# Cross attention: division, sum and statistics of a batch one turn late, head transposes split, sums and logits on GpSimd

## What was changed

The division of a batch's heads (`heads_divided`) and its row statistics (`row_stats`) run one turn later on VectorE, the first between the inverse roots and the rest of the normalisation, the second behind it. The sum with X goes to GpSimd for all but the last two batches. The mean squares of the coming batch are taken before the copies of kT. TensorE transposes one half of the head outputs before the products of the coming batch, and the other half behind the transposes of q and k. GpSimd makes the logits of batches 0 to 4, by a product and eight halving sums. The doubling of X goes from VectorE to ScalarE.

```diff
 # GpSimd
-            def turn(new, old):
-                if old:
-                    norm_tail(*old, 4)
-
-            staggered(pool, turn)
+            def logit(b):
+                if b == 0:
+                    pool.wait_ge(w5_in, 96)
+                pool.drain()
+                pool.tensor_tensor(F["junk"], X[:, b, :], wr, ALU.mult)
+                pool.drain()
+                n = C // 2
+                while n:
+                    pool.tensor_tensor(F["junk"][:, 0:n], F["junk"][:, 0:n], F["junk"][:, n:2 * n], ALU.add)
+                    pool.drain()
+                    n //= 2
+                pool.tensor_scalar(F["logit"][:, b:b + 1], F["junk"][:, 0:1], br, None, ALU.add).then_inc(S["F_logit"], 1)
+
+            for b in range(B):
+                j, p = divmod(b, 2)
+                if b < B - 2:
+                    pool.wait_ge(S["A_div"], B + b + 1)
+                    pool.tensor_tensor(R[:, p, :], X[:, b, :], crossed(p), ALU.add).then_inc(S["A_x_bias"], 1)
+                norm_tail(j, p, 4)
+                if 0 < b <= EARLY:
+                    logit(b - 1)
+                if b == B - 2:
+                    logit(EARLY)
 # VectorE
-            def normalise_qk(j, p):
+            def mean_squares(j, p):
 
                 dve.wait_ge(S["E_sq"], nth(j, p))
                 dve.tensor_reduce(msq[:, p, :], WK[2][:, p, 0:512].rearrange("p (h d) -> p h d", d=D2), AX.X, ALU.add)
                 dve.drain()
                 dve.tensor_scalar(msq[:, p, :], msq[:, p, :], RMS_EPS, None, ALU.add)
+
+            def inverse_roots(j, p):
                 dve.drain()
                 inv_sqrt(msq[:, p, :], rms[:, p, :], rec[:, p, :])
+
+            def normalise_qk(j, p):
...
-            def residual(j, p):
+            def heads_divided(j, p):
                 dve.wait_ge(S["E_o"], nth(j, p))
                 o = PS[:, 4 * p + 2:4 * p + 4, :].rearrange("p k (h d) -> p (k h) d", d=PAD)
                 dve.reciprocal(rec[:, p, 0:H2], o[:, :, D2])
                 dve.drain()
-                att = WK[3][:, p, H2 * PAD:H2 * PAD + C]
-                dve.tensor_tensor(att.rearrange("p (h d) -> p h d", d=D2), o[:, :, 0:D2],
-                                  rec[:, p, 0:H2].unsqueeze(2).broadcast_to([P, H2, D2]), ALU.mult)
-                dve.drain()
-                r_free(j, p, 4)
-                dve.tensor_tensor(R[:, p, :], X[:, j * 2 + p, :], att, ALU.add)
+                dve.tensor_tensor(crossed(p).rearrange("p (h d) -> p h d", d=D2), o[:, :, 0:D2],
+                                  rec[:, p, 0:H2].unsqueeze(2).broadcast_to([P, H2, D2]), ALU.mult).then_inc(S["A_div"], 1)
+
+            def row_stats(j, p):
+                if j == PAIRS - 1:
+                    dve.drain()
+                    r_free(j, p, 4)
+                    dve.tensor_tensor(R[:, p, :], X[:, j * 2 + p, :], crossed(p), ALU.add)
+                else:
+                    dve.wait_ge(S["A_x_bias"], nth(j, p, before=B))
                 ln_stats(j, p, 4)
...
-            def turn(new, old):
+            def turn(new, old, coming):
+                older = divmod(2 * old[0] + old[1] - 1, 2) if old and old != (0, 0) else None
+                if new and new != (0, 0):
+                    inverse_roots(*new)
+                if older and new:
+                    heads_divided(*older)
                 if new and new != (0, 0):
                     normalise_qk(*new)
-                if new is None:
-                    for b in range(EARLY, B - 1):
-                        logit(b)
-                    diagonals(range(EARLY, B - 1))
+                if older and new:
+                    row_stats(*older)
+                if coming:
+                    mean_squares(*coming)
+                if new:
+                    copy_kT(*new, 0)
+                    copy_kT(*new, 1)
+                    if new == (PAIRS - 1, 1):
+                        heads_divided(*old)
+                        row_stats(*old)
+                else:
                     dve.wait_ge(S["F_got"], 16)
+                    highest(0, EARLY, F["row"])
                     ranks(0, EARLY, F["row"])
                     picks(0, EARLY)
-                if old:
-                    residual(*old)
-                if new:
-                    copy_kT(*new)
-                    b = 2 * new[0] + new[1] - 2
-                    if b == 0:
-                        dve.wait_ge(w5_in, 96)
-                    if 0 <= b < EARLY:
+                    for b in range(EARLY + 1, B - 1):
                         logit(b)
-
-            staggered(dve, turn)
+                    dve.wait_ge(S["F_logit"], B - 1)
+                    diagonals(range(EARLY, B - 1))
+                    heads_divided(*old)
+                    row_stats(*old)
+
+            staggered_ahead(turn)
...
-            dve.tensor_scalar(F["R"], X[:, :, :], 2.0, None, ALU.mult)
 # ScalarE
+            act.wait_ge(normed, 1 + 5 * B)
+            act.activation(F["R"][:, 0:B - 1, :], X[:, 0:B - 1, :], ACT.Copy, scale=2.0)
+            act.wait_ge(normed, 2 + 5 * B)
+            act.activation(F["R"][:, B - 1, :], X[:, B - 1, :], ACT.Copy, scale=2.0)
 # TensorE
-            def transpose_o(j, p):
-                for i in range(2):
-                    pe.wait_ge(S["E_oT_sb"], nth(j, p, 2, i + 1))
-                    for g in range(4):
-                        last = pe.transpose(bank(p, 2 + i)[:, g * P:(g + 1) * P], OT(p)[:, (4 * i + g) * P:(4 * i + g + 1) * P], ident)
-                last.then_inc(S["E_o"], 1)
+            def transpose_o(j, p, i):
+                pe.wait_ge(S["E_oT_sb"], nth(j, p, 2, i + 1))
+                for g in range(4):
+                    last = pe.transpose(bank(p, 2 + i)[:, g * P:(g + 1) * P], OT(p)[:, (4 * i + g) * P:(4 * i + g + 1) * P], ident)
+                if i:
+                    last.then_inc(S["E_o"], 1)
...
                 if old:
-                    transpose_o(*old)
+                    transpose_o(*old, 0)
                 if coming:
+                    if old:
+                        pe.wait_ge(S["E_oT_sb"], nth(*old, 2, 2))
                     context_keys(*coming)
                     cross_queries(*coming)
                 if new:
                     transpose_qk(*new)
+                if old:
+                    transpose_o(*old, 1)
```

More of the change, by code:

```diff
@@ L451, in cross_in, with crossed @@
             return PS[:, 6 + k, :] if (j, p) == (0, 0) else bank(p, k)
+        def crossed(p):
+            return WK[3][:, p, H2 * PAD:H2 * PAD + C]
         def VP(p):
@@ L1253, in _ @@
                 if b == B - 1:
+                    mean_squares(0, 0)
+                    inverse_roots(0, 0)
                     normalise_qk(0, 0)
@@ L1263, in residual, with copy_kT @@
                 dve.drain()
-                att = WK[3][:, p, H2 * PAD:H2 * PAD + C]
-                dve.tensor_tensor(att.rearrange("p (h d) -> p h d", d=D2), o[:, :, 0:D2],
-                                  rec[:, p, 0:H2].unsqueeze(2).broadcast_to([P, H2, D2]), ALU.mult)
-                dve.drain()
-                r_free(j, p, 4)
-                dve.tensor_tensor(R[:, p, :], X[:, j * 2 + p, :], att, ALU.add)
+                dve.tensor_tensor(crossed(p).rearrange("p (h d) -> p h d", d=D2), o[:, :, 0:D2],
[7 more added lines that the diff above has]
+                    dve.wait_ge(S["A_x_bias"], nth(j, p, before=B))
                 ln_stats(j, p, 4)
-            def copy_kT(j, p):
-                for i in range(2):
-                    dve.wait_ge(S["E_kT"], nth(j, p, 2, i + 1))
-                    dve.tensor_copy(ET(p, 2 + i), bank(p, 2 + i).bitcast(BF16)).then_inc(S["E_kT_sb"], 1)
+            def copy_kT(j, p, i):
+                dve.wait_ge(S["E_kT"], nth(j, p, 2, i + 1))
+                dve.tensor_copy(ET(p, 2 + i), bank(p, 2 + i).bitcast(BF16)).then_inc(S["E_kT_sb"], 1)
             def logit(b):
                 dve.wait_ge(normed, 2 + 4 * B + b + 1)
-                dve.tensor_tensor_reduce(F["junk"], X[:, b, :], wr, 1.0, 0.0, ALU.mult, ALU.add, F["raw"][:, b:b + 1])
+                dve.tensor_tensor_reduce(F["tmp"][:, 0:2, :].rearrange("p b n -> p (b n)"), X[:, b, :], wr, 1.0, 0.0, ALU.mult, ALU.add, F["raw"][:, b:b + 1])
                 dve.drain()
@@ L1287, in diagonals, with highest @@
                 last.then_inc(S["F_diag"], 1)
+            def highest(lo, hi, row):
+                dve.tensor_reduce(F["max"][:, lo:hi], row, AX.X, ALU.max)
             def ranks(lo, hi, row):
-                dve.tensor_reduce(F["max"][:, lo:hi], row, AX.X, ALU.max)
                 for b in range(lo, hi):
@@ L1314, in picks @@
                 dve.tensor_tensor(F["e"][:, at], F["logit"][:, at], F["max"][:, at], ALU.subtract).then_inc(S["F_rank"], 1)
-            def turn(new, old):
+            def turn(new, old, coming):
[4 more added lines that the diff above has]
+                    heads_divided(*older)
                 if new and new != (0, 0):
                     normalise_qk(*new)
```

(24 more changed lines are left out.)

## What the kernel has to compute

```python
def _L1_xattn_ref(x, context, Wq, Wk, Wv):       # 32 heads of 8 channels
    q, k_raw, v_raw = x @ Wq.T, context @ Wk.T, context @ Wv.T
    ...
    q, k = _rmsnorm(q), _rmsnorm(k)              # over the 8 channels of a head
    attn = jax.nn.softmax(jnp.einsum('bhnd,bhmd->bhnm', q, k) * scale, axis=-1)
    return jnp.einsum('bhnm,bhmd->bhnd', attn, v) ...
x = _layernorm(x + _L1_xattn_ref(x, ctx_2048, Wq, Wk, Wv), axis=-1)

def _L1_ffn_ref(x, Wr, br, W1, b1, W2, b2):
    logits = (x @ Wr + br)[..., 0]
    weights, idx = jax.lax.top_k(logits, 16)     # 16 of 128 tokens a batch
    h = jax.nn.gelu(fx @ W1 + b1, approximate=False)
    out_l = h @ W2 + b2
    ...
    return x.at[bidx, tokens].add(xw)
```

## Where the time went without the edit

| what | value |
|---|---|
| time, median of 3 runs | 652.02 us (651.77 to 652.04) |
| the profiled execution: its own time, its span | 651.26 us, 649.5 us |
| busy over the span: PE, DVE, ACT, POOL | 87%, 70%, 39%, 48% |
| one turn of cross attention, 557.70 to 569.00 us (11.30 us): PE, DVE, ACT, POOL busy | 10.14, 9.88, 8.13, 2.12 us |
| the last such turn, 592.00 to 603.30 us: PE, DVE, ACT, POOL busy | 8.28, 9.61, 7.77, 2.05 us |
| last turn and top-k, 603.30 to 623.40 us (20.10 us): PE, DVE, ACT, POOL busy | 14.65, 18.02, 5.30, 4.09 us |

### One profiled run, no edit

How to read it: one execution, slowest core, us unless ns; L and a number is a source line. 1 busy time by engine, 2 the same in 40 slices (tenths; PEclk the granted TensorE clock), 3 DMA queues, 4 the chain that set the end, 5 groups by cost and what they waited for, 6 DMA issues and landing times.

```text
span 649.5 us, 11405 instructions
## 1 busy us (share of the span) xinstructions
PE 565.1 (87%) x4043; PEld 456.5 (70%) x4043; DVE 455.4 (70%) x982; ACT 251.2 (39%) x736; POOL 313.6 (48%) x387
## 2 busy tenths in 40 slices
PE   1799979885889899998789999999999889988782
PEld 0687758774788566665778898898898577766672
DVE  4999999999874732221777777776754468888846
ACT  3323323323323333332042532542443468676420
POOL 0135566676633077765376767767755122121201
PEclk9999989996879999999799999999999999999867
DMA  7200000253002233502100001400000000000001
GB/s 269 62 20 18 17 17 17 45 219 130 9 26 82 111 105 118 200 26 89 33 18 16 2 17 50 179 1 2 0 2 1 9 10 19 10 10 18 2 1 66
DMA packets 15177, 33.19 MB, mean 51 GB/s; under 512 B 2609, under 2 KB 11601, under 8 KB 14225
## 3 DMA queue, kind: packets, MB, share of 16 engines
q1 hardware_dynamic: 12768, 25.91, 11.9%
q0 software_dynamic: 2208, 6.03, 3.0%
q10 hardware_dynamic: 144, 0.52, 0.3%
HBM read 27.32 MB, written 5.14 MB: 50 GB/s over the span
## 4 chain that ended last, share of the span: by engine, by line
PE 37%; issue 26%; POOL 11%; DVE 11%; POOLq 8%; ACT 3%; DMA 2%; DVEq 2%; SPq 0%; ACTq 0%
PE PS L2044 7%; PE PS L2002 6%; PE PS L1912 4%; PE PS L2018 3%; POOL WK L306 3%; PE PS L1763 2%; POOLq L584 2%; POOL shift L571 2%; POOLq L589 2%; PE PS L1933 2%; POOL X L548 2%; PE PS L2028 1%; ACT WK L1575 1%; PE PS L1931 1%; PE PS L2037 1%
## 5 line engine op out<-in xcount | busy, mean ns | idle before, releaser
L1382 ACT ACTIVATE WK<-PS 128x256 f32<-128x256 f32 (+4 forms) x158 | 65.0, 450 | 75.2 <-PE PS L2028 14.3
L2002 PEld LDWEIGHTS PS<-XT,big 128*128 128x128 f32 x512 | 61.3, 197 | 9.6 <-DVE WK L1210 6.2
L2002 PE MATMUL PS<-XT,big 128*128 128x128 f32 x512 | 65.5, 283 | 2.6 <-DVE WK L1183 2.1
L1575 ACT ACTIVATE WK<-PS,nmx 128x64 f32<-128x64 f32 (+1 forms) x128 | 41.5, 353 | 64.3 <-DVE nmx L1218 64.3
L2044 PE MATMUL PS<-big,WK 128*128 128x256 f32 x256 | 56.7, 380 | 0.7 <-ACT WK L1382 0.7
L2044 PEld LDWEIGHTS PS<-big,WK 128*128 128x128 f32 x256 | 48.1, 190 | 7.7 <-ACT WK L1382 1.5
L544 POOL TENSOR_TENSOR ve<-mv,const 128x1 f32<-128x1 f32 x16 | 3.0, 190 | 102.8 <-DVE mv L743 102.8
L306 POOL TENSOR_TENSOR WK<-down 128x320 f32<-128x320 f32 x32 | 22.0, 720 | 61.8 <-DVE WK L812 61.8
L689 POOL TENSOR_TENSOR WK<-WK 128x512 f32<-128x512 f32 x32 | 41.2, 1287 | 19.0 <-DVE WK L1210 19.0
L1210 DVE TENSOR_TENSOR WK<-PS,const 64x512 f32<-64x512 f32 x64 | 44.1, 688 | 0.9
L1720 PE MATMUL PS<-WK,const 128*128 128x256 f32 x192 | 42.6, 380 | 0.3 <-DVE WK L857 0.2
(11 more groups left out here) (316 smaller groups left out, 1393.3 us busy)
## 6 DMA issues: line engine op xcount, KB each, us to landing
gu_w<-in_gu_w SPq DMA_DIRECT2D x1, 3528.0 KB, 11.3
WK<-taps_dram SPq DMA_DIRECT2D x16, 128.0 KB, 2.9
WK<-in_expert_down_w SPq DMA_DIRECT2D x1, 2048.0 KB, 7.7
big<-in_wq SPq DMA_DIRECT2D x1, 2048.0 KB, 7.7
big<-in_wo SPq DMA_DIRECT2D x1, 2048.0 KB, 7.8
signs<-back_dram SPq DMA_DIRECT2D x8, 256.0 KB, 2.8
down<-in_ctxE SPq DMA_DIRECT2D x1, 1536.0 KB, 12.0
x_dram<-X SPq DMA_DIRECT2D x8, 128.0 KB, 1.7
```

The costliest lines, as they stand in the source:

```text
L1382: return act.activation(dst, src, ACT.Copy)
L1575: last = act.activation(weights(i)[:, n * w:(n + 1) * w], PS[:, k, n * w:(n + 1) * w], ACT.Exp, bias=nmx[:, b % 2, h:h + 1], scale=D1 ** - ...
L2002: last = pe.matmul(item_ps(2 + i)[:, n * T:(n + 1) * T], wq[:, k, c:c + D1], XT[:, b % 2, k, :], start=(k == 0), stop=(k == KC - 1))
```

## On the chip

Change in run time: +0.45%.

The change makes the kernel slower. The medians of 6 runs each are 654.96 us after and 651.96 us before (three of those before are the ones ahead); the ratio of the runs is 1.0045, with a 95% interval of 1.0033 to 1.0056. The profiled execution after took 655.62 us, 4.36 us more than that of before, so the profiles show somewhat more than the medians.

What follows compares the result with a forecast made beforehand. Stage turns were taken as bound by VectorE and a TensorE-ScalarE loop, the loop setting the turn afterwards. Savings 2.6 + 0.5 + 0.5 - 0.8 = 2.8 us took 652 us to 649.2 us, range 647.2 to 651.2 us.

Steps and rivals of the forecast that it cites:

- A turn is held by two chains, and TensorE's loop shrinks to about 10.85 us: Stage turns of 11.38 us: VectorE and the TensorE-ScalarE loop both shorten; the loop sets the turn, 2.6 us less in five.
- Taking the sum and the logits from VectorE leaves it 10.3 to 10.8 us a turn: VectorE's turn: sheds the sum, about 0.5 us, in every turn and a logit, about 0.6 us, in four.
- GpSimd has room, 5 us on top of 2.1 in 11: GpSimd's turn: sum and logit of ten dependent small operations add an estimated 5 us to 2.1; it has 11.
- a logit of 8 us or more: GpSimd's turns: strongest way to a slower kernel, late sums, statistics and diagonals, some 5 us; slower by over 0.2%: 0.09.
- The end of the stage loses about 0.8 us: Stage end: copies of kT wait for transposes, no longer hidden behind the division, delaying the last statistics by about 0.8 us.
- The doubling moved to ScalarE gives 0.5 us: Stage end: the 1.22 us doubling leaves VectorE's stream but had hidden part of a wait, so 0.5 us is won.
- The gain itself: The stage's turns: 2.6 us less in five turns plus 0.5 us in the turn without a coming batch.
- the turn without a coming batch: Stage turn hanging on VectorE alone, which TensorE awaits for 1.31 us; claimed to give another 0.5 us.

## Afterwards

### Why the prediction was wrong

The forecast was 2.8 us less, 649.2 us; the kernel took 3.0 us more. Point by point:

- **A turn is held by two chains, and TensorE's loop shrinks to about 10.85 us.** About right as the length of the loop: where GpSimd made no logit, turns took 10.66, 10.94 and 10.47 us. But the forecast took a turn of 11.38 us for each of five, and turns in which VectorE had made no logit had taken 10.87 and 10.86 already, so there was little to win in them.
- **Taking the sum and the logits from VectorE leaves it 10.3 to 10.8 us a turn.** This is the step that failed first. It priced the work that left VectorE and took the time of the rest as unchanged, whatever GpSimd did beside it. VectorE needed 11.6 to 12.05 us a turn in the four turns in which GpSimd made a logit. The eight operations of the inverse roots took 3.42 us beside GpSimd's product and halving sums instead of 2.43, and the casts 1.40 instead of 1.03, as GpSimd's sum with X was pushed onto them. That is 1.36 us lost for 0.64 us moved. With the eight halving sums left out, and nothing else (so that the logit is not computed), the kernel took 650.58 us, 0.76% under the changed kernel; with the logits made by VectorE again, 652.13 us; and the kernel before with nothing but these logits moved to GpSimd slowed from 652.32 us (its median in that series) to 653.63 us. The logits on GpSimd are the main cause of the slowdown: against making them on VectorE they cost the changed kernel 0.51%, or 3.3 us, while the whole slowdown is 3.0 us.
- **GpSimd has room, 5 us on top of 2.1 in 11.** True: it was busy for 5.7 us of a turn, and its logit took 4.3 us (569.92 to 574.26). The room was there and was the wrong question. The forecast looked for harm from GpSimd only in a logit of 8 us or more, which would make the next sum late; a logit half as long did the harm by standing in VectorE's way.
- **The end of the stage loses about 0.8 us.** The forecast saw that the copies of kT would now wait for the transposes of q and k, and they did; the size was not right. From the last of those transposes to the statistics of batch 7 the kernel lost 2.5 us, 16.72 against 14.21, all of it before VectorE was through with the copies and the head output of batch 6. The forecast rested on a trace in which those transposes took 1.95 us. In the changed kernel TensorE had waited 3.20 us for VectorE, its granted clock averaged 0.79 of 2.4 GHz over the five us around them, a mix of its two levels, and the transposes took 2.89 us, with the copies of kT and the head output of batch 6 waiting behind them. In a kernel with the new order and VectorE's own logits, whose transposes kept 1.95 us, the same stretch lost 1.3 us; so by an estimate from these two kernels about half of the 2.5 us goes with the order and the rest with the lower clock. With the head output of batch 6 back in front of the copies on VectorE, and its last transposes back in front of those of q and k on TensorE, this piece took 14.52 us and the kernel 653.16 us, 0.38% less. The copies that VectorE used to make after 2.1 us of other work had not been on the path; the new order put them there.
- **The doubling moved to ScalarE gives 0.5 us.** It gave nothing. From the statistics of batch 7 to the next rank VectorE needed 6.12 us, before 6.16; it now waits 1.01 us for TensorE there instead of working.
- **The gain itself.** With the halving sums left out the seven turns took 75.30 us, 3.0 less than before, and the forecast was 3.1. The match is in part luck, for the gain lay elsewhere: 2.7 us in the four turns in which VectorE had made a logit, 0.1 us in the two ahead of them, and 0.2 us in the turn without a coming batch, where 0.5 was forecast. It is also the gain of a kernel that does not compute the logits; with VectorE making them, the turns won 2.1 us. With both costs undone (logits on VectorE, head output first) the kernel took 650.94 us, 0.9975 of the kernel before: the gain was there, and the two costs outweighed it.

The Trainium skill's page "SBUF — State Buffer", section "Who interferes with whom", states that a VectorE instruction with two inputs in SBUF contends with a GpSimd instruction that reads SBUF, that the shared ports are an exclusive lock, and that the order of issue decides who blocks. The trace agrees: the operation on two SBUF tensors that started inside GpSimd's product ended 0.07 us after it, the one that had started 0.04 us before it kept its 0.23 us, and with the halving sums left out only the former stayed long (0.50 us).

The Trainium skill's page "Perfetto Trace Analysis", section "Optimizing Scalar/DVE Operations", says that moving work between VectorE and GpSimd might not help, because they share this port. The case bears this out for the logits: 653.63 us against 652.32 with them alone moved.

### What to carry to other kernels

An operation moved to GpSimd costs VectorE whatever GpSimd's instructions block beside it: before moving it, look which of VectorE's operations will run at the same time and how many inputs they read from SBUF. A chain of short GpSimd operations beside a chain of short dependent VectorE operations can cost at every link, as here, where up to seven operations in a row were stretched. And a copy out of PSUM that stands behind other work is hidden by it: when that work moves away, the transposes' full time, at whatever clock they then get, comes onto the path.

### What the runs showed of the hardware that was not expected

- Five VectorE operations in a row of 128x64 elements, 0.23 us each, took 0.50, 0.52, 0.39, 0.32 and 0.29 us beside GpSimd operations of falling width. The GpSimd instructions beside them took 0.46, 0.32, 0.25 and 0.23 us after the product of 0.69 us: each stretch follows the single instruction beside it, not GpSimd's busy share.
- A cast with one input in SBUF was stretched as well, the pair 1.40 us instead of 1.03, beside a GpSimd sum that was running when it began. In the turns in which that sum had almost ended when the casts began, they took 1.03 to 1.08 us.
- The 32 transposes of q and k of the last batch took 1.95, 2.89, 3.29, 3.49 or 3.56 us in different kernels after TensorE's waits of 1.3 to 3.2 us. The length of the wait alone doesn't order them: after 2.42 us they took 3.56 us in one kernel and 1.95 in another, and after 1.62 us they took 3.56 us too, at a granted clock of 0.52. What decides it stays open. The block of 32 products of the experts, where the granted clock rises from 0.50 to 1.00, took 5.30 to 6.79 us in the same kernels; what is behind the statistics of batch 7 took 34.32 us with the block at 5.30 and 35.75 us with it at 6.72.
